# A decoder of six stages on 8 cores: one block of engine programs in place of six, and unpadded keys with alternating score products in the axial attention

## The diff under test

One block holds the whole decoder, so that no barrier stands between stages. In its place engines wait for single events: for a half of the normed x (`row_ready`), or for ScalarE to have left the stage before (`act_has_left`). The warming products behind each stage become 66 (46 behind the opening one). In the axial stage the keys of two heads share 128 partitions as the queries do (`kT`), the score products read only their head's 64 rows, and products of head n and of head n - 12 are issued in turn; with 12 in place of 11 steps of lag these two always lie in opposite halves. Eight warming products are put into each of the first 14 steps and four ahead of each transposition of the first queries. All eight landing slots of the sign weights are now memory of their own, loaded from the start of the stage on.

```diff
+LN_WARM = 66
...
         scaled = dve.tensor_scalar(out(q), w["rows"](q), w["mv"][:, q, 0:1], w["rstd"][:, q:q + 1], ALU.subtract, ALU.mult)
         if signal is None:
             steps.mark(scaled)
+            core.row_at[q:q + 1] = [steps.n]
         else:
             scaled.then_inc(signal, 1)
...
+    def row_ready(self, eng, q):
+
+        eng.wait_ge(self.rows.sem, self.row_at[q])
+
+    def act_has_left(self, eng):
+
+        if self.acts_left:
+            eng.wait_ge(self.act_left, self.acts_left)
+
+    def stage_left(self, eng):
+
+        self.row_ready(eng, QT - 1)
+        self.act_has_left(eng)
...
-        block = ctx.enter_context(nc.Block())
+        block = core.block
...
-            keep_warm(core, pe, q_ps, WARM + 10)
+            keep_warm(core, pe, q_ps, LN_WARM - 20)
...
-            act.activation(junk[:, 0:1], ff.scale[:, 0:1], ACT.Silu)
+            act.activation(junk[:, 0:1], ff.scale[:, 0:1], ACT.Silu).then_inc(core.act_left, 1)
...
+            core.act_has_left(pe)
 
             for q in range(QT):
+                core.row_ready(pe, q)
...
-            keep_warm(core, pe, a_ps[:, 0, :], WARM + 30)
+            keep_warm(core, pe, a_ps[:, 0, :], LN_WARM)
...
-    SLOTS, OWN, CHUNK, PIECE = 8, 4, 1024, 512
-
-    def __init__(self, nc, ctx, of, spare):
-        self.of, self.chunks, self.spare = of, of.shape[0], spare
+    SLOTS, CHUNK, PIECE = 8, 1024, 512
...
-        self.raw = sb("raw", [P, self.OWN, self.CHUNK], F32)
+        self.raw = sb("raw", [P, self.SLOTS, self.CHUNK], F32)
...
-    LAG = GH + 3
+    LAG = GH + 4
...
+    WARM_ROWS, WARM_STEP = 4, 8
...
-        kTz = m.sb("kTz", [P, H, S], F32R)
+        kT = m.sb("kT", [P, H // 2, S], F32R)
...
-            signed.load(sp, 0, signed.OWN)
-            sp.wait_ge(f_full, len(ROTATED) + QT)
-            signed.load(sp, signed.OWN)
+            core.stage_left(sp)
+            signed.load(sp)
...
-            def greatest(n):
-                g, pair, e = head_of(n)
+            def greatest_wait(n):
+                g = n // GH
                 if n % GH == 0:
 
-                    if g == 0:
-                        pe.wait_ge(keys_blank, 3)
                     taken(("k", g, QT - 1))
                     taken(("q", g, QT - 1))
                 if n >= 2:
 
                     pe.wait_ge(a_out, n - 1)
-                for q in range(QT):
-                    mm = pe.matmul(a_ps[:, n % 2, q * S:(q + 1) * S], qTx[:, g % 2, pair, q * P:(q + 1) * P],
-                                   kTz[:, GH * g + 2 * pair + e, :], start=True, stop=True)
-                mm.then_inc(a_full, 1)
-
-            def scores(n):
+
+            def greatest(n, q):
                 g, pair, e = head_of(n)
+                rows = slice(XD * e, XD * (e + 1))
+                return pe.matmul(a_ps[:, n % 2, q * S:(q + 1) * S], qTx[rows, g % 2, pair, q * P:(q + 1) * P],
+                                 kT[rows, PAIRS * g + pair, :], start=True, stop=True)
+
+            def scores_wait(n):
+                g = n // GH
                 if n == 0:
 
                     pe.wait_ge(v_out, QT)
@@ -1846,10 +1873,29 @@
                 if n >= 2:
 
                     pe.wait_ge(s_out, n - 1)
-                for k in range(QT):
-                    mm = pe.matmul(s_ps[:, n % 2, k * S:(k + 1) * S], kTz[:, GH * g + 2 * pair + e, k * P:(k + 1) * P],
-                                   qTm[:, g % 2, pair, :], start=True, stop=True)
-                mm.then_inc(s_full, 1)
+
+            def scores(n, k):
+                g, pair, e = head_of(n)
+                rows = slice(XD * e, XD * (e + 1))
+                return pe.matmul(s_ps[:, n % 2, k * S:(k + 1) * S], kT[rows, PAIRS * g + pair, k * P:(k + 1) * P],
+                                 qTm[rows, g % 2, pair, :], start=True, stop=True)
+
+            def products(n):
+
+                m = n - LAG
+                if 0 <= n < H:
+                    greatest_wait(n)
+                if 0 <= m < H:
+                    scores_wait(m)
+                for t in range(QT):
+                    if 0 <= n < H:
+                        mm = greatest(n, t)
+                        if t == QT - 1:
+                            mm.then_inc(a_full, 1)
+                    if 0 <= m < H:
+                        mm = scores(m, t)
+                        if t == QT - 1:
+                            mm.then_inc(s_full, 1)
...
             for n in range(-1, STEPS):
-                if 0 <= n < H:
-                    greatest(n)
+                if 0 <= n < LAG + 2:
+                    keep_warm(core, pe, o_ps[:, 0, :], WARM_STEP)
+                products(n)
                 for use in over[n]:
+                    if n == -1 and use[0] == "q":
+                        keep_warm(core, pe, o_ps[:, 0, :], WARM_ROWS)
                     rows_over(use)
                     if use == ("k", 0, QT - 1):
                         for q in range(QT):
                             values(q)
-                if 0 <= n - LAG < H:
-                    scores(n - LAG)
...
-            keep_warm(core, pe, s_ps[:, 0, :], WARM)
+            keep_warm(core, pe, s_ps[:, 0, :], LN_WARM)
...
-            act.wait_ge(blanked, 1)
-
-            act.copy(kTz[0:XD, 1::2, :], blank[0:XD, :].unsqueeze(1).broadcast_to([XD, H // 2, S])).then_inc(keys_blank, 1)
...
-            act.activation(signed.scale[:, :], s_ps[:, 1, 0:2], ACT.Copy, scale=1.0 / (127.0 * signed.chunks * P * signed.CHUNK / 2))
+            act.activation(signed.scale[:, :], s_ps[:, 1, 0:2], ACT.Copy, scale=1.0 / (127.0 * signed.chunks * P * signed.CHUNK / 2)).then_inc(core.act_left, 1)
...
-                dve.tensor_copy(kTz[0:XD, GH * g:GH * (g + 1):2, cols], t[0:XD])
-                dve.tensor_copy(kTz[XD:P, GH * g + 1:GH * (g + 1):2, cols], t[XD:P]).then_inc(k_out, 1)
+                dve.tensor_copy(kT[:, PAIRS * g:PAIRS * (g + 1), cols], t).then_inc(k_out, 1)
 
             for j, (of, q) in enumerate(ROTATED):
-                if j in (1, 2):
-
-                    dve.wait_ge(blanked, 1)
-                    heads = slice((j - 1) * H // 2, j * H // 2, 2)
-                    dve.tensor_copy(kTz[XD:P, heads, :], blank[XD:P, :].unsqueeze(1).broadcast_to([XD, H // 4, S])).then_inc(keys_blank, 1)
                 rotate(j, of, q)
...
-            keep_warm(core, pe, y_ps[:, 0, :], WARM)
+            core.act_has_left(pe)
+            keep_warm(core, pe, y_ps[:, 0, :], LN_WARM)
...
+        act_left = ctx.enter_context(nc.semaphore("act_left"))
+        block = ctx.enter_context(nc.Block())
+        core = Core(nc, x, ident, identb, ones, waits, minus_half, root_asked, root_given, rows_done, block, act_left)
...
+            core.acts_left = 1
...
-                signed = SignedWeights(nc, two, a["l1_ff"], place[:, 0:8 * D].rearrange("p (c n) -> p c n", c=4))
+                signed = SignedWeights(nc, two, a["l1_ff"])
                 axial_attention_stage(core, xw, signed, ff.rounded, places)
+                core.acts_left = 2
                 quantised_ffn_stage(core, signed, 2048, everywhere("l1_b1", 2048), everywhere("l1_b2", D),
                                     out.rearrange("(t p) n -> p t n", p=P), stored)
```

More of the change, by code:

```diff
@@ L120, with __init__ @@
 class Core:
-    def __init__(self, nc, x, ident, identb, ones, waits, minus_half, root_asked, root_given, rows):
+    def __init__(self, nc, x, ident, identb, ones, waits, minus_half, root_asked, root_given, rows, block, act_left):
         self.nc, self.x, self.ident, self.identb, self.ones, self.waits = nc, x, ident, identb, ones, waits
         self.minus_half, self.root_asked, self.root_given = minus_half, root_asked, root_given
-        self.rows = rows
+        self.rows, self.block, self.act_left = rows, block, act_left
+        self.row_at, self.acts_left = [], 0
+    def row_ready(self, eng, q):
[6 more added lines that the diff above has]
+        self.act_has_left(eng)
     def apart(self, eng):
@@ L929, in _ @@
         def _(pool):
+            core.stage_left(pool)
             for f in range(EARLY, FT):
@@ L973, in _ @@
                     up(i)
-            keep_warm(core, pe, a_ps[:, 0, :], WARM + 30)
+            keep_warm(core, pe, a_ps[:, 0, :], LN_WARM)
         @block.scalar
         def _(act):
+            core.row_ready(act, QT - 1)
             for q in range(QT):
@@ L1010, in _ @@
         def _(dve):
+            core.act_has_left(dve)
             def ternary(f):
@@ L1533, with __init__ @@
 class SignedWeights:
-    SLOTS, OWN, CHUNK, PIECE = 8, 4, 1024, 512
-    def __init__(self, nc, ctx, of, spare):
-        self.of, self.chunks, self.spare = of, of.shape[0], spare
+    SLOTS, CHUNK, PIECE = 8, 1024, 512
+    def __init__(self, nc, ctx, of):
+        self.of, self.chunks = of, of.shape[0]
         self.pieces = self.chunks * self.CHUNK // self.PIECE
```

(15 more changed lines are left out.)

## The program it belongs to

```python
x = _layernorm(x + _L0_attn_ref(x, ...))
x = _layernorm(x + _L0_xattn_ref(x, ctx, mask, ...))
x = _layernorm(x + _L0_ffn_ref(x, ...))           # ternary weights
x = _layernorm(x + _L1_attn_ref(x, ...))          # latent attention
x = _layernorm(x + _L1_xattn_ref(x, ctx, pos, pos, ...))
x = _layernorm(x + _L1_ffn_ref(x, ...))           # sign weights, 8-bit rows

def _L1_xattn_ref(x, ctx, pos_map, ctx_pos_map, Wq, Wkv, Wout, bout):
    q = (x @ Wq).reshape(b, n, 32, 16)
    k, v = jnp.split(ctx @ Wkv, 2, axis=-1)       # 32 heads of 16 each
    q = apply_axial_rope(q, pos_map)
    k = apply_axial_rope(k, ctx_pos_map)
    logits = jnp.einsum('bqhd,bkhd->bhqk', q, k) * scale
    w = jax.nn.softmax(logits, axis=-1)
    attn = jnp.einsum('bhqk,bkhd->bqhd', w, v)
    return attn.reshape(b, n, 512) @ Wout + bout
```

## Where the time went without the edit

| | us |
|---|---|
| median of 3 runs (range) | 444.03 (438.19 to 470.31) |
| the profiled execution's own time | 436.95 |
| span of its slowest core, core 6 | 435.2 |
| spans of the 8 cores | 422.0 to 435.2 |
| TensorE busy, of the span | 378.8 (87%) |
| VectorE busy | 275.4 (63%) |
| ScalarE busy | 228.2 (52%) |
| GpSimd busy | 182.0 (42%) |

### Profiler output for the unedited kernel

One profiled execution on the slowest core, in us unless ns is written; L12 is line 12 of the kernel. 1 busy time (PEld: TensorE's weight loads), 2 busy tenths in 40 slices (PEclk: granted clock), 3 DMA queues, 4 the chain that ended last, 5 costly groups with the idle time before them and its releaser, 6 DMA issues. The chain is left out here.

```text
span 435.2 us, 7191 instructions; the slowest of 8 cores (422.0 to 435.2 us)
## 1 busy us (share of the span) xinstructions
PE 378.8 (87%) x2662; PEld 289.6 (67%) x2664; DVE 275.4 (63%) x670; ACT 228.2 (52%) x531; POOL 182.0 (42%) x172
## 2 busy tenths in 40 slices
PE   6977798999969889886899999988978998989964
PEld 4666787989858778785355868767546765438632
DVE  3174476666686599537355665434679988757865
ACT  2254999798651566202446536430664678622670
POOL 1367347262281889116000333631469527602201
PEclk9999698999998999999999999999995899999989
DMA  7986797922004578999100000000522154003001
GB/s 216 272 242 219 138 298 218 245 93 96 2 2 146 162 233 252 311 341 300 41 2 0 1 2 1 2 0 2 195 75 118 67 175 147 2 2 123 2 0 48
DMA packets 20629, 52.08 MB, mean 120 GB/s; under 512 B 2417, under 2 KB 6001, under 8 KB 19954
## 3 DMA queue, kind: packets, MB, share of 16 engines
q1 hardware_dynamic: 20594, 51.62, 38.0%
HBM read 51.09 MB, written 0.52 MB: 119 GB/s over the span
## 5 line engine op out<-in xcount | busy, mean ns | idle before, releaser
L391 POOL TENSOR_TENSOR s_wl<-s_landing,s_wh 128x512 fp32r<-128x512 f32 x20 | 25.6, 1302 | 31.0 <-ACT s_wh L674 30.9
L1150 POOL CAST ff_rounded<-l_o_wo 128x512 fp32r<-128x512 f32 x16 | 9.8, 611 | 68.2 <-PE s_y_ps L1300 62.5
L85 POOL TENSOR_TENSOR s_rstd<-s_var,minus_half 128x1 f32<-128x1 f32 x12 | 8.0, 671 | 65.9 <-DVE s_var L67 54.1
L391 POOL TENSOR_TENSOR s_wl<-s_landing,ff_rounded 128x512 fp32r<-128x512 f32 x20 | 25.6, 1304 | 18.0 <-ACT ff_rounded L674 18.0
L855 POOL TENSOR_SCALAR s_below<-ff_raw,ff_half 128x512 f32<-128x512 f32 x18 | 31.0, 1739 | 3.7 <-POOLq L201 2.1
L1386 ACT ACTIVATE s_p<-s_ms,s_nmax 128x128 f32<-128x128 f32 (+1 forms) x32 | 14.3, 447 | 25.4 <-DVE s_nmax L1481 25.2
L1215 PE MATMUL s_s_ps<-l_wqb,s_lT 128*128 128x512 f32 x48 | 23.3, 628 | 4.3 <-DVE s_pe L1459 3.9
L1933 ACT ACTIVATE s_space<-s_s_ps 128x512 f32<-128x512 f32 x32 | 19.1, 602 | 12.4 <-PE s_s_ps L1850 12.1
L767 DVE CUSTOM_DVE_ANT_0 s_ms<-s_s_ps,s_bias 128x256 f32<-128x256 f32 x32 | 12.3, 419 | 20.9 <-PE s_s_ps L518 20.8
L1300 PE MATMUL s_y_ps<-ff_rounded 128*128 128x512 f32 x96 | 24.1, 399 | 1.4 <-DVE ff_rounded L1519 1.4
L1998 DVE TENSOR_REDUCE s_nmax<-s_a_ps 128x2 f32<-128x512 f32 x32 | 21.7, 688 | 5.7 <-PE s_a_ps L1834 5.5
(11 more groups left out here) (330 smaller groups left out, 1147.5 us busy)
## 6 DMA issues: line engine op xcount, KB each, us to landing
ff_raw<-in_l_ff SPq DMA_DIRECT2D x18, 768.0 KB, 8.5
s_landing<-in_l_xwq SPq DMA_DIRECT2D x16, 256.0 KB, 8.0
s_landing<-in_l_xwo SPq DMA_DIRECT2D x4, 1024.0 KB, 11.6
l_o_wo<-in_l_wo SPq DMA_DIRECT2D x1, 4096.0 KB, 29.8
sg_raw<-in_l_ff SPq DMA_DIRECT2D x8, 512.0 KB, 5.0
ff_raw<-in_l_ff SPq DMA_DIRECT2D x8, 512.0 KB, 5.1
l_wqb<-in_l_wqb SPq DMA_DIRECT2D x3, 1024.0 KB, 12.0
ff_raw<-in_l_wv SPq DMA_DIRECT2D x2, 512.0 KB, 7.2
```

What stands on the lines that cost most here:

```text
L391: pool.tensor_tensor(part(wl, g, c), landing[:, c * 512:(c + 1) * 512], part(wh, g, c).bitcast(F32), ALU.subtract).then_inc(w_lo, 1)
```

## Expected

Bounds: barriers between stages; in the axial stage TensorE at half clock, then busy throughout, with VectorE close behind. Terms 5.8 + 1.5 + 3.0 + 0.5 - 1.0 = 9.8 us off about 438 gave 428 us, 420 to 437 in 8 of 10 cases.

## Timing with the edit

Change in run time: -1.1%.

The changed kernel took 437.82 us in the median of 4 runs (434.2 to 464.74), the kernel before 441.18 beside it. The ratio is 0.9889 with a 95% interval of 0.9841 to 0.9936: some 4.9 us of 438 are gone, where 9.8 were forecast. In two of the four the clock of some cores was lowered as a whole (441.0 and 464.74 us), and such executions are not in the ratios; where a profile holds two such cores, its stages are read on the other six.

A forecast was written before the change was run, and what follows sets the result against it.

The forecast's parts named there:

- stage seams: Between stages: barrier removal, single waits and shorter warming save 1.9, 1.0, 2.3 and 0.6 us, 5.8 together.
- axial steps and their start: Axial stage: 1.5 us from full clock, 3.0 from the later steps, 0.5 from blanks that go; 5.0 us in all.
- a longer tail: End of the axial stage: one step more of lag costs 1.0 us.
- the first two seams: Behind the opening and ternary stages: 1.9 and 1.0 us saved, the second discounted for VectorE's wait for a DMA.
- The axial seam and start: Ahead of the axial steps: transposes of x's second half end about 2.3 us earlier; blanks that go give 0.5.
- the blanks that are gone: Blanks on ScalarE (3.61 us) and VectorE (twice 1.23) run beside TensorE's projections; dropping them saves 0.5 us.
- The first twelve steps: Axial stage, 324.5 to 340 us, TensorE at half clock: full clock returns 1.5 us, as VectorE is nearly as busy.
- the case of a low clock: Clock stays at 0.50 in the axial steps; warming products cost 0.9 us in each of 12 steps: 439 us.
- The later steps: Axial stage at full clock: 3.0 us saved, mostly the second key copy, until VectorE's 688 ns maximum sets the pace.
- The last seam: Between the axial and last stages: the earlier start saves 0.6 us.

## Review

### Why the prediction was wrong

**The outcome.** The forecast was 9.8 us less by three terms: stage seams 5.8, axial steps and their start 5.0, a longer tail -1.0. Measured were 4.9 us (ratio 0.9889, 0.9841 to 0.9936), and 437.82 us lies just above the range of 420 to 437. Two of its four executions, 434.2 and 434.64 us, lie inside; what is off is the gain, which is half of the forecast one. Medians over the cores show where it comes from: the axial stage gives 3.3 us up to the first row maximum and 2.9 in the steps and takes 1.3 more in its tail, 4.9 together; the ternary stage gives 0.9, the latent one takes 1.5, the last 0.1. **The main cause of the gain is thus the axial stage: its earlier start (3.3 us), and its last twenty steps, with two heads' products side by side (3.6 us).** With only the seams changed and the axial stage's steps left as they were the kernel took 0.9943 of before (0.9922 to 0.9964), so by the ratios the seams are worth some 2.5 us, and the axial stage's own changes the other 2.4. **What is missing of the 9.8 is first the two early seams, whose gain was swallowed in the latent stage, most of it by the wait for a late load (3.5 us between what was counted and what was measured), then the first twelve axial steps, which were to give 1.5 us and took 0.8 more (2.3 us).**

**The step that failed: the first two seams (2.9 us counted).** The seams do what was said of them in their place: behind the ternary stage TensorE starts 1.5 us earlier (3.6 us behind the last residual sum, in place of 5.1), and the ternary stage is 0.9 us shorter. None of it arrives. VectorE must then wait for a 2 KB load of positions, queued behind 4 MB of weights, and that load's time hangs on the DMA queue, not on the stage's start: its first use comes 59.3 us behind the opening stage's last residual sum before and 59.9 after. The stretch from the transposes up to the query projections grew from 14.0 to 16.4 us, by all that the two seams had gained (0.9 and 1.5). The prediction saw the wait (8.74 us on VectorE) and took off 0.7 us for it, where it should have struck out both seams ahead of it, since all work ahead of a fixed landing time is off the path. With the seams alone changed the latent stage was 1.7 us longer as well, and the axial seam gave 2.1. With the three small loads moved ahead of the 4 MB the stretch fell to 11.4 us, and the changed kernel to 0.9781 (0.9736 to 0.9827), a median of 428.55 us.

**What that doesn't settle.** The kernel before gained as much from the same move (0.9886, 0.9829 to 0.9943), so the landing time alone isn't the whole loss. With the loads moved, the latent stage of the changed kernel took 111.5 us against 110.3, although it begins 1.5 us earlier. The rest goes with TensorE's clock, which fell to 0.50 on seven of the eight cores, and on one of eight in the kernel before with the same move. On the core that kept it the stage took 108.8 us, so that the seam's 1.5 us did arrive. On three cores the clock fell for 6.8 us behind the seam itself, where with 66 in place of 110 warming products TensorE now sits idle for 1.4 us ahead of the second half's transposes (on all eight cores); they had 14.8 us in place of 11.4 up to the query projections. On the four others it fell behind these and cost some 2.5 us. On one of these four in detail: VectorE's rotation took 1.29 us in place of 0.22, beside a GpSimd subtraction of 1.27 us, TensorE waited 2.97 us in place of 1.82, and its clock fell; all four show such a rotation and a wait of 2.6 to 3.0 us, the other four neither. Twenty more warming products at this seam removed the first kind of loss and not the second, and the time stayed at 0.9773 (0.9695 to 0.9851). Whether the collision alone stands behind the second kind was not tried, nor what the 3.4 us of half clock cost that all eight cores have in the ternary stage behind the first seam, with 46 warming products in place of 90.

**The axial seam and start (2.8 us counted, 3.3 measured): right.** The transposes of x's second half start 0.06 us behind x, where the stage's first ones came 1.87 us behind it. Beside the kernel with the seams alone the stretch up to the first maximum fell from 22.0 to 20.8 us. These 1.1 us are what the blanks that are gone and the warming products ahead of the first queries brought together, where 0.5 was counted for the blanks.

**The first twelve steps (1.5 us gain counted, 0.8 us loss measured): right in the clock, wrong in what it gives.** The clock is 1.00 in these steps on all cores, where the stretch from 315 to 360 us had 0.81 to 0.87. But the warming products took back more than the clock gave. The prediction also took its 15 us for these steps from one of the only two cores that needed so much; on the other six they took 13.8 to 13.9 us at the same half clock. The first of these steps, with the products for the row maxima (L1862) and the warming (L181):

```profile
324.24 0.47 PE L1862 MATMUL s_a_ps<-s_kT,ff_rounded 64*128 64x256 f32 x2 [0.30 <-ACT ff_rounded L1975]
...
324.64 0.62 PE L181 MATMUL s_o_ps<-identb 128*128 128x128 bf16 x8
...
325.19 0.50 PE L1862 MATMUL s_a_ps<-s_kT,ff_rounded 64*128 64x256 f32 x2
...
325.63 0.62 PE L181 MATMUL s_o_ps<-identb 128*128 128x128 bf16 x8
...
326.18 0.50 PE L1862 MATMUL s_a_ps<-s_kT,ff_rounded 64*128 64x256 f32 x2
```

Each lot of eight holds TensorE for 0.55 us, until the next head's products start (324.64 to 325.19), twelve times, 6.6 us in all. TensorE is busy 14.52 of 14.8 us in this stretch and VectorE 11.82, so these steps are bound by TensorE, and nearly half of its time is warming. So the twelve took 14.7 us on every core, against 13.9 in the median at half clock without it. The prediction had this cost only for the case of a low clock. The warming is still what makes the change pay: without it the kernel took 1.0068 of before (1.0045 to 1.0091), 7.9 us more than with it, because the clock then fell to 0.50 in the first steps and stayed there for 20 us on four cores and for 31 to 41 on the others, into the later steps. Those grew from 25.1 to 29.7 us in the median, while the first twelve took 14.5. Fewer than eight products per step were not tried.

**The later steps (3.0 us counted, 3.6 measured): right in size, not in where most of it was to come from.** The twenty steps behind the first twelve took 25.1 us in place of 28.8, on all eight cores alike. The prediction put this mostly on the second key copy that is gone from VectorE. But steps without a key copy shrank too, because the products of two heads now run at the same time in the two halves of the array. Before:

```profile
356.29 0.50 PE L1834 MATMUL s_a_ps<-s_kTz,ff_rounded 128*128 128x256 f32 x2
...
356.63 0.40 PE L1850 MATMUL s_s_ps<-s_qTm,s_kTz 128*128 128x256 f32 x2
...
356.96 0.64 PE L1865 MATMUL s_f_ps<-s_space,s_v 128*32 128x256 f32 x8
...
357.53 0.50 PE L1834 MATMUL s_a_ps<-s_kTz,ff_rounded 128*128 128x256 f32 x2
```

After:

```profile
353.30 0.38 PE L1862 MATMUL s_a_ps<-s_kT,ff_rounded 64*128 64x256 f32 x1
...
353.30 0.38 PE L1880 MATMUL s_s_ps<-s_qTm,s_kT 64*128 64x256 f32 x1
...
353.52 0.28 PE L1862 MATMUL s_a_ps<-s_kT,ff_rounded 64*128 64x256 f32 x1
353.52 0.28 PE L1880 MATMUL s_s_ps<-s_qTm,s_kT 64*128 64x256 f32 x1
...
353.73 0.64 PE L1911 MATMUL s_o_ps<-s_space,s_one 128*32 128x256 f32 x8
...
354.30 0.38 PE L1862 MATMUL s_a_ps<-s_kT,ff_rounded 64*128 64x256 f32 x1
```

Four products take 0.67 us from first start to the next group before (356.29 to 356.96), and 0.43 after (353.30 to 353.73), with both of a pair starting in the same 10 ns. The Trainium skill, page "TensorE: Matmul & The Clock Gate", section "Part 3: Packing small matmuls — row/col tiling", says that products in different row groups run concurrently, and the equal starts agree. A step without transposes fell from 1.24 to 1.00 us, one with transposes from 1.61 to 1.47. The two changes were not run apart. That VectorE soon sets the pace holds for the last eight heads, where it is busy 9.93 of 10 us (354 to 364); in the ten before these TensorE is busy throughout and VectorE for 8.49.

**The tail, longer by one step of lag (1.0 us counted, 1.3 measured): right.** **The last seam (0.6 us counted): gained and not seen at the end.** VectorE's scaling of the x unit comes 0.7 us earlier behind the axial stage's end, on all cores, but the last stage took 36.1 us against 36.0. On four of eight cores an addition on GpSimd (2.36 us) now fell onto VectorE's small scaling of the x unit or the product ahead of it, which took 2.2 to 2.3 us in place of 0.2, as it had on one of eight before; with the addition moved back the stage was 35.7 us, and the time 0.9824 (0.9771 to 0.9878), which can't be told from the changed kernel's. That part stays open.

### What to carry to other kernels

Before a saving is summed, follow the path on to the next wait whose end does not depend on it: a load far back in a busy DMA queue is such a wall, and every saving ahead of it counts zero until the load is moved. Put small tables that a stage needs first ahead of the large weights that it needs last; here three loads of 66 KB together were worth 1.1% in either kernel. Warming products inside a loop are to be costed at the full clock too, as work that can set the pace, and judged with the clock that they hold in the steps behind them as well. And read a stage's time on all cores before a saving is taken from it: the slowest core of the whole kernel needn't be typical of the stage.

### What the runs showed of the hardware that was not expected

- Once at half clock, TensorE can stay there while it is hardly idle: on one core without warming in the steps the granted clock was 0.50 from 336 to 363 us, with 26.46 of 27 us busy by the profile, and 0.99 in the next 9 us. Over the eight cores it came back after 20.5 us at best; with padded keys, in the same steps, after 13.7 us on six cores and 17.1 on two. Why was not tried.
- A wait of TensorE costs more than its length: without the wait for the rotated keys the stretch behind it shrank as well, from 38.2 to 36.7 us, in which it has the same work. With the wait that stretch took 38.0 to 39.6 us on the five cores whose clock fell, and 36.6 to 36.7 on the three whose clock did not.
- VectorE and GpSimd met in places that no semaphore shows: 1.29 us for a 0.22 us rotation, 2.20 us for a 0.23 us scaling, each ending with GpSimd's two-operand instruction. Where stages start earlier, such meetings move: that of the scaling was on one of eight cores before, on all eight with the seams alone changed, and on four in the changed kernel.
